# Graph convolution: GpSimd waits for each row's last gather to land before it issues the next row's

## The edit

At the end of each row, behind the issue of its last gather, GpSimd waits on that tile's landing semaphore; only then does it go on to the next row. This holds for the 110 rows of each layer, 220 waits. The second layer's first pass over the single-row tiles of its first 18 rows has no such wait.

```diff
@@ -579,6 +579,8 @@
                 for g in range(NR):
                     for t in tiles_of(layer, g):
                         gather(layer, g, t)
+                    k = NUMBER[layer, g, tiles_of(layer, g)[-1]]
+                    pool.wait_ge(tile_landed[k % LANDINGS], landed(k))
             for i in range(LANDINGS):
                 pool.wait_ge(tile_landed[i], last_landed(1, i))
```

## The computation

```python
def _gin_conv(x, src, dst, n, W1, b1, gamma, beta, W2, b2):
    agg = jax.ops.segment_sum(x[src], dst, num_segments=n)
    h = x + agg
    h = jax.nn.relu(_batchnorm(h @ W1 + b1, gamma, beta))
    return jax.nn.relu(h @ W2 + b2)
...
h = jnp.maximum(_layernorm(x, axis=-1), 0.0)
h = _batchnorm(h, g0, b0)
h = _gin_conv(h, src, dst, n, W1a, b1a, g1, bt1, W1b, b1b)
h = _gin_conv(h, src, dst, n, W2a, b2a, g2, bt2, W2b, b2b)
return x + jax.nn.relu(h)
```

## Where the time went without the edit

| | |
|---|---|
| time, median of 3 runs | 3166.26 us |
| the profiled execution's own time | 3162.83 us |
| its span in the trace | 3161.0 us |
| TensorE matmul busy | 2477.4 us (78%) |
| VectorE busy | 1713.0 us (54%) |
| GpSimd busy | 1894.6 us (60%) |
| GpSimd, the gathers' line | 1,980 issues, 1873.0 us busy, 946 ns each |
| queue of the gathers | 165,440 packets, 585.85 MB, 58.5% of the 16 DMA engines' span |
| chain that ended last | PE 42%, DMA 29%, DVE 14%, POOL 10% |

### Its profile

The page is one execution under the profiler, slowest core; times in us unless marked ns, Lnnn a source line. Parts: engine busy times, 40 slices in busy tenths (PEclk is TensorE's granted clock), DMA queues, the critical chain, the costliest instruction groups (busy, mean ns, idle before and its releaser), DMA issues.

```text
span 3161.0 us, 30789 instructions
## 1 busy us (share of the span) xinstructions
PE 2477.4 (78%) x10828; PEld 1957.4 (62%) x10828; DVE 1713.0 (54%) x3202; ACT 451.6 (14%) x1311; POOL 1894.6 (60%) x2003
## 2 busy tenths in 40 slices
PE   0085028888989898888988889988888888888878
PEld 0084026666767676667666648766666666666666
DVE  5999974444444444444445645544444444444458
ACT  8745031000000000000003830000000000000027
POOL 2000027777777777777772177777777777777730
PEclk8557568999999999999999879999999999999999
DMA  6581027777777777777775989877777777777768
GB/s 204 197 278 38 0 69 232 237 237 237 237 237 237 237 237 237 237 237 237 237 237 172 329 274 301 266 237 238 238 238 238 237 237 238 237 237 238 238 191 255
DMA packets 268115, 709.25 MB, mean 224 GB/s; under 512 B 39498, under 2 KB 130262, under 8 KB 267954
## 3 DMA queue, kind: packets, MB, share of 16 engines
q0 software_dynamic: 165440, 585.85, 58.5%
q1 hardware_dynamic: 102514, 121.33, 11.8%
HBM read 614.35 MB, written 92.69 MB: 224 GB/s over the span
## 4 chain that ended last, share of the span: by engine, by line
PE 42%; DMA 29%; DVE 14%; POOL 10%; issue 4%; ACT 1%; SPq 0%; DVEq 0%; POOLq 0%; ACTq 0%
PE agg_ps L648 34%; DMA rows<-node_rows,src_all 27%; POOL rows L566 9%; DVE work L1015 5%; DVE work L1016 5%; PE mm_ps L772 3%; PE mm_ps L690 3%; PE mm_ps L694 1%; DMA rows<-in_x 1%; ACT acc L882 1%; DVE work L1418 1%; DVE acc L1424 0%; DMA work<-in_src 0%; DVE rows L1052 0%; POOL rows L551 0%
## 5 line engine op out<-in xcount | busy, mean ns | idle before, releaser
L566 POOL DMA_INDIRECT rows<-node_rows,src_all x1980 | 1873.0, 946 | 1136.2 <-issue 423.7
L648 PE MATMUL agg_ps<-rows,work 128*128 128x257 f32 (+1 forms) x7920 | 1883.5, 391 | 319.1 <-DMA rows<-node_rows,src_all 313.1
L648 PEld LDWEIGHTS agg_ps<-rows,work 128*128 128x128 f32 x7920 | 1471.4, 192 | 711.7 <-DMA rows<-node_rows,src_all 263.5
L1257 DVE SCALAR_TENSOR_TENSOR acc<-agg_ps,in_first,acc 128x256 f32 (+1 forms) x238 | 115.4, 485 | 1322.8 <-PE agg_ps L648 1319.4
L838 ACT ACTIVATE bn_root<-bn_var 128x2 f32<-128x2 f32 x3 | 0.6, 198 | 2390.2 <-DVE bn_var L1186 2390.2
L1213 DVE TENSOR_TENSOR work<-code_all,lane_ps 128x1280 f32<-128x1280 f32 x220 | 325.1, 1478 | 1.0 <-issue 1.0
L1219 DVE TENSOR_TENSOR work<-lane_all,lane_ps 128x512 f32<-128x512 f32 (+1 forms) x422 | 243.0, 615 | 0.0
L690 PE MATMUL mm_ps<-sum_major,w_a 128*128 128x256 f32 x784 | 198.5, 386 | 2.1 <-DVE sum_major L1272 1.3
L772 PE MATMUL mm_ps<-w_b,work 128*128 128x256 f32 x784 | 176.6, 388 | 25.6 <-ACT work L894 17.5
L772 PEld LDWEIGHTS mm_ps<-w_b,work 128*128 128x128 f32 x784 | 140.2, 193 | 62.0 <-ACT work L894 27.1
L894 ACT ACTIVATE work<-acc,bn_shift,bn_scale 128x128 f32<-128x128 f32 x392 | 166.2, 485 | 12.2 <-PE mm_ps L772 9.2
(11 more groups left out here) (229 smaller groups left out, 1296.1 us busy)
## 6 DMA issues: line engine op xcount, KB each, us to landing
node_rows<-acc SPq DMA_DIRECT2D x141, 260.0 KB, 4.4
rows<-node_rows,src_all POOLq DMA_INDIRECT x1980, 4.2
node_rows<-acc SPq DMA_DIRECT2D x27, 910.0 KB, 4.3
node_rows<-acc SPq DMA_DIRECT2D x126, 130.0 KB, 3.6
acc<-in_x SPq DMA_DIRECT2D x13, 896.0 KB, 11.0
rows<-in_x SPq DMA_DIRECT2D x13, 896.0 KB, 7.1
out<-acc SPq DMA_DIRECT2D x13, 896.0 KB
acc<-in_x SPq DMA_DIRECT2D x1, 768.0 KB
```

The lines of the kernel that those rows point to most:

```text
L566: pool.indirect_dma_start(tile_rows(k, 0, ROWS_OF[t] * DP), None, tables[layer][0:NPOS if layer and g < TWICE and t >= LAST_PAIRED else TA ...
L648: mm = pe.matmul(bank[:, 0:width], hot[:, unit * P:(unit + 1) * P], tile_rows(k, row, width), start=(start and n == 0), stop=(stop and n = ...
L1257: dve.scalar_tensor_tensor(to, agg_ps[g % 2][:, 0:width], lanes[:, g:g + 1], to, ALU.mult, ALU.add).then_inc(sums_added, 1)
```

## A guess before measuring

The prediction took GpSimd's issue rate to bound the edge walks. To 3166 us it added 409 us (352 us for 201 nine-gather rows, 57 us for 18 others), stating about 3,572 us, between 3,510 and 3,660 us.

## Timing with the edit

The kernel now needs 13.4% more time.

The changed kernel takes 3588.62 us (median of 8 runs, 3584.92 to 3591.96) against 3165.25 us for the kernel before in the same comparison: a ratio of 1.1341, 95% interval 1.1328 to 1.1353, so 423 us slower. Its profiled span is 3587.3 us, 426.3 us above the one before.

What follows compares the result with a forecast made beforehand.

Steps and rivals of the forecast that it cites:

- GpSimd's issue rate bounds the walks: Edge walks: GpSimd starts a gather every 1.25 us; 1,980 of them make 2,475 us of the 3,161 us span.
- The price of a row is landing - 1.25 us + a step: Nine-gather row ends: 2.9 - 1.25 + 0.2 = 1.85 us, taken as 1.75 us; 201 rows cost 352 us.
- The eighteen six-gather rows: Second walk's first 18 rows: last gather, a two-row tile, lands in about 4.2 us; 3.15 us each, 57 us.
- TensorE's backlog: Second walk's first 18 rows: TensorE busy 39.9 of 40 us, so a little of the wait may hide; no size given.
- Counting and adding up: Whole kernel: 201 nine-gather rows at 352 us, 18 further rows at 57 us, summed as 3166 + 409, about 3572 us.
- First gathers landing sooner on the emptier queue: Start of each row: emptier queue lets first gathers land a little sooner, but that no longer sets the pace.
- TensorE's clock, named as the upper side: Walks: granted clock, 1.00 before, might fall in each row's longer gaps, towards the range's upper side; no separate size.
- The strongest rival: Walks: gathers run far ahead, TensorE sets the pace, waits hide; stays at 3,166 us; chance within 0.2% 0.01.

## Review

### Why the prediction was right

The forecast was 3,572 us, between 3,510 and 3,660; the kernel took 3588.62 us against 3165.25 us before. The main cause of the 423 us: GpSimd is the only issuer of the gathers and starts one each 1.25 us with no slack while the edges are walked; the new wait makes it stand still, once a row of edges, until the gather just issued has landed. With the same 220 waits on tiles already landed the kernel took 3168.42 us, no more than before (ratio 0.9997, 0.9987 to 1.0006). So it is neither the wait nor its place but the landing laid open. (A row of edges is nine gathers, and the waits of the second layer's first 18 rows stand behind six.)

- **GpSimd's issue rate bounds the walks: right.** With the change in place and half of TensorE's products left out the kernel took 3593.4 us, 424 us above the kernel before, against 423 us with all of them; before and after alike, gathers within a row start 1.25 us apart, of which 0.30 us is the step between them.
- **The price of a row is landing - 1.25 us + a step: right in form, a little small in size.** The forecast took 1.75 us for a nine-gather row, with landings of 2.7 to 2.9 us and a step of 0.2 us; the traces have 1.89 us. Both terms were small: over the 200 row ends the last gather landed in 2.88 us on average, which with the forecast's 0.2 us leaves 1.83 us, and the next issue started 0.26 us behind the landing, which makes it 1.89 us. The landings themselves did not change (2.86 us on average in the kernel before, over the 175 of them that its trace has), so an average over the trace of before would have given the first of the two. 200 rows x 0.14 us is 28 us, more than the whole error.
- **The eighteen six-gather rows: right.** Forecast 3.15 us each, measured 2.98 us (gap 3.28 instead of 0.30 us), 54 us in all where the forecast had 57. It allowed for a little to hide behind TensorE's backlog, since TensorE was busy 39.9 of 40 us there. Nothing hid: such tiles landed in 3.97 us on average after the change where the forecast took 4.2, and 3.97 - 1.25 + 0.26 is the measured 2.98 us.
- **Counting and adding up: small slips, and a little luck.** 200 nine-gather row ends stand in front of another issue, not 201 (2 us), and one stall of 3.8 us early in the first walk of the kernel before was absorbed. These and the 3 us of the six-gather rows took back some 9 of the 28 us. The forecast's terms add to 3166 + 409 = 3,575 us, not to the 3,572 it states.
- **First gathers landing sooner on the emptier queue: wrong for most rows, and without effect.** In the nine-gather rows the first gather landed in 4.27 us on average before and after, probably because the three small tiles ahead of it had left the queue nearly empty already. In the six-gather rows it did land sooner, 4.26 instead of 5.09 us.
- **TensorE's clock, named as the upper side: it fell and cost nothing.** The granted clock was 1.00 in the first walk before and 0.92 after, and matmuls took 417 ns instead of 391. With half of the products left out it fell to 0.75, with the same time. TensorE had the idle time to work more slowly in: it waited 313 us for gathers before and 576 us after.
- **The strongest rival, that gathers run far ahead in the ring of buffers and TensorE sets the pace: didn't come.** If TensorE set the pace, GpSimd would stand waiting for it to free buffers. In the walks of the kernel before it did so once, for 3.8 us; all other gaps were the plain 0.30 us step. So there was no lead in which the waits could hide. A lead made by order can hide them: with the wait put behind the next row's first gather the kernel took 3322.94 us in its one run, 154 us above the kernel before instead of 423.

That the price goes with the landing awaited is shown by the wait moved behind each row's third gather, whose tile of three node rows lands in about 5.1 us: 4060.98 us in its one run, 892 us more than before, for the same number of waits.

The Trainium skill, in DMA: Bandwidth & Descriptors, section "Anatomy of one DMA — SWDGE (gpsimd) path", gives such a transfer about 2.0 us of fixed cost, most of it the confirmation that the last byte has landed, plus its bytes over 436 GB/s. An estimate by that page for the last tile of a row (128 x 1,040 bytes, 0.3 us) is 2.3 us, and for the first (four times as much, 1.2 us) 3.2 us. The traces agree on a landing that is mostly fixed, but have 2.88 and 4.27 us on average from the issue's start, so the measured figures stand. In Perfetto Trace Analysis, section "DMA Instruction — SWDGE (GPSIMD)", the Trainium skill says that the profiler's end of such an instruction is the end of descriptor writing and not of the transfer; this trace agrees, with 0.95 us of busy time on the row and a landing 2.9 us after its start.

### What to carry to other kernels

When one engine issues every transfer back to back, a wait for its latest transfer costs (landing - issue interval + the step past the semaphore) each time, here 2.88 - 1.25 + 0.26 = 1.89 us on average, and the number of times is the loop's count. Take the landing as an average over the trace, not from one or two rows. Waiting for an older transfer that had landed was free here, and one issue put between the transfer and its wait took one issue interval off the price. To find which engine paces a loop, look for the one whose gaps are all its minimal step, and don't read idle time or a slower clock on the consumer as the cause: take half of its work away and see whether the time moves.

### What the runs showed that I had not expected

- TensorE's granted clock fell from 1.00 to 0.92 in the first walk (500 to 1600 us) with the change, and to 0.75 in the same stretch with half of its products left out as well, though TensorE was still busy 767 of 1,100 us by its records. Longer stops alone don't explain it: with the wait behind each row's third gather GpSimd stood still 4.37 us a row instead of 2.19, and the clock of that stretch was 0.96. What it follows stays open. With half of the products the mean of one matmul rose from 417 to 567 ns; how much of this is the clock isn't shown, as only each tile's first product is left in the mean.
- An issue of a gather takes GpSimd 0.95 us whether the tile holds 128 or 512 node rows (the shortest of all is 937 ns, the median 946 ns), while the landing goes from 2.8 to over 5 us by size and place in the queue: the fourth gather of a nine-gather row, of two node rows a lane, landed in 4.8 us with the change and in 3.4 us where a wait ahead of it had drained the queue.
